# Deep attention: the products of P and V in two halves around the transposes of the keys

## The edit

`values` takes a part. Part 0 waits as before and issues the products of the first two of the four groups of heads; part 1 issues the other two and signals the end of the products. `turn_keys(k + 1)` stands between them.

```diff
-                def values(n):
+                def values(n, part):
...
-                    pe.wait_ge(d_pT, 2 * m + 2)
...
-                    for j in range(PAIRS // 2):
+                    if part == 0:
+                        pe.wait_ge(d_pT, 2 * m + 2)
...
+                    for j in (2 * part, 2 * part + 1):
...
-                    ins.then_inc(d_oT_ps, 1)
+                    if part:
+                        ins.then_inc(d_oT_ps, 1)
...
                     project_queries(k + 1, 1)
-                    values(k - 1)
+                    values(k - 1, 0)
                     turn_keys(k + 1)
+                    values(k - 1, 1)
                     turn_p(k, 0)
```

More of the change, by code:

```diff
@@ L1101, in values @@
                     m = T * l + n
-                    pe.wait_ge(d_pT, 2 * m + 2)
[L1103 to L1109, removed]
-                    for j in range(PAIRS // 2):
+                    if part == 0:
+                        pe.wait_ge(d_pT, 2 * m + 2)
+                        pe.wait_ge(d_vw[n % 2], 64 * T * l + 128 * (n // 2 + 1))
+                        if n:
+                            pe.wait_ge(d_vnext[(n - 1) % 2], 16 * T * l + 32 * ((n - 1) // 2 + 1))
+                            pe.wait_ge(d_xT, m)
+                        if n + 1 < T:
+                            pe.wait_ge(d_v, m + 2)
+                        apart(pe)
+                    for j in (2 * part, 2 * part + 1):
                         for w in range(NQ):
```

## What the kernel has to compute

```python
DEPTH, HEADS, DIM_HEAD, WINDOW = 6, 16, 64, 32
def attn_layer(x, Wqkv, qs, ksc, Wo):
    q, k, v = jnp.split(x @ Wqkv, 3, -1)          # to (b, heads, n, 64)
    q = l2norm(q) * qs
    k = l2norm(k) * ksc
    q = q * cos * scale + rotate_half(q) * sin * scale
    k = k * cos * inv + rotate_half(k) * sin * inv
    out = local_attention(q, k, v)                # window of 32 sees itself and the one before
    return out @ Wo
def local_attention(q, k, v):
    ...
    sim = jnp.einsum('bhwie,bhwje->bhwij', bq, bk2) * QK_SCALE
    sim = jnp.where(mask, -jnp.finfo(sim.dtype).max, sim)
    attn = jax.nn.softmax(sim, -1)
    out = jnp.einsum('bhwij,bhwje->bhwie', attn, bv2)
```

## Baseline

| | before |
|---|---|
| time, median of 3 runs | 4914.65 us (4905.18 to 4916.91) |
| the profiled execution | 4900.16 us, span 4898.4 us |
| PE busy | 4382.4 us (89%) |
| DVE busy | 3355.5 us (69%) |
| ACT busy | 3403.0 us (69%) |
| POOL busy | 2242.2 us (46%) |
| granted TensorE clock, mean | 0.956 |

### One profiled run, no edit

How to read it: one execution, slowest core, us unless ns; L and a number is a source line. 1 busy time by engine, 2 the same in 40 slices (tenths; PEclk the granted TensorE clock), 3 DMA queues, 4 the chain that set the end, 5 groups by cost and what they waited for, 6 DMA issues and landing times.

```text
span 4898.4 us, 169315 instructions
## 1 busy us (share of the span) xinstructions
PE 4382.4 (89%) x68987; PEld 3042.4 (62%) x68987; DVE 3355.5 (69%) x6986; ACT 3403.0 (69%) x9956; POOL 2242.2 (46%) x1185
## 2 busy tenths in 40 slices
PE   6999987759999799998899988999889998899986
PEld 4888864436666566665566665666656666566664
DVE  5777776567777477774677756777557775577765
ACT  4666642338888388884688856888658886488872
POOL 0000000026666266662566635666346664366652
PEclk9999988879999899999999998999989999999998
DMA  1000000012222022221222211222112222022221
GB/s 55 1 2 2 1 19 0 0 30 65 69 70 68 29 62 70 64 71 36 59 69 65 72 45 50 67 68 71 54 34 70 71 65 70 23 71 66 69 66 49
DMA packets 167610, 243.73 MB, mean 50 GB/s; under 512 B 41180, under 2 KB 65440, under 8 KB 165664
## 3 DMA queue, kind: packets, MB, share of 16 engines
q1 hardware_dynamic: 166816, 232.71, 17.9%
HBM read 27.06 MB, written 4.19 MB: 6 GB/s over the span
## 4 chain that ended last, share of the span: by engine, by line
PE 42%; ACT 24%; issue 12%; DVE 3%; POOL 2%; ACTq 0%; DVEq 0%; DMA 0%; POOLq 0%; SPq 0%
PE ps L1016 13%; ACT arena L1262 11%; PE ps L1116 8%; PE ps L1082 8%; ACT arena L1246 4%; ACT arena L1225 3%; ACT arena L1287 3%; PE ps L1205 3%; PE ps L1190 3%; PE ps L1191 3%; PE ps L1079 2%; ACT arena L1274 1%; PE ps L1054 1%; PE ps L1126 1%; ACT XT L1281 1%
## 5 line engine op out<-in xcount | busy, mean ns | idle before, releaser
L1262 ACT ACTIVATE arena<-ps,arena 128x64 f32<-128x64 f32 x3072 | 1197.3, 418 | 256.1 <-DVE arena L1394 256.0
L1016 PE MATMUL ps<-Wqkv,XS 128*128 128x512 f32 x2304 | 1222.2, 633 | 70.0 <-ACT XT L1281 36.3
L949 POOL TENSOR_TENSOR arena<-arena 128x1024 f32<-128x1024 f32 x192 | 452.1, 2355 | 882.9 <-DVE arena L1357 882.9
L1262 ACT ACTIVATION_READ_ACCUMULATOR arena<-ps,arena 128x1 f32 x3072 | 673.3, 219 | 0.0
L937 POOL TENSOR_TENSOR arena<-arena,half 128x16 f32<-128x16 f32 x192 | 563.0, 2932 | 126.4 <-ACT arena L1262 112.4
L929 POOL TENSOR_TENSOR arena<-arena,half 128x16 f32<-128x16 f32 x192 | 556.7, 2899 | 75.5 <-DVE arena L1368 75.5
L1016 PEld LDWEIGHTS ps<-Wqkv,XS 128*128 128x128 f32 x2304 | 375.5, 195 | 289.2 <-issue 219.9
L1116 PEld LDWEIGHTS ps<-arena 64*64 64x64 f32 x24576 | 392.4, 136 | 212.4 <-issue 211.9
L1365 DVE TENSOR_REDUCE floored<-arena 128x16 f32<-128x1024 f32 x384 | 466.7, 1215 | 78.1 <-ACT arena L1225 77.8
L1116 PE MATMUL ps<-arena 64*64 64x32 f32 x24576 | 422.2, 221 | 73.7 <-issue 68.4
L1082 PEld LDWEIGHTS ps<-arena 64*32 64x32 f32 x24576 | 364.8, 107 | 181.2 <-issue 180.1
(11 more groups left out here) (182 smaller groups left out, 7943.0 us busy)
## 6 DMA issues: line engine op xcount, KB each, us to landing
arena<-arena SPq DMA_DIRECT2D x1152, 128.0 KB
arena<-arena SPq DMA_DIRECT2D x768, 64.0 KB, 2.1
Wqkv<-in_L_ffn_Wqkv SPq DMA_DIRECT2D x7, 1536.0 KB, 6.6
Wo<-in_L_ffn_Wo SPq DMA_DIRECT2D x7, 512.0 KB, 7.4
X<-in_L_attn_x SPq DMA_DIRECT2D x4, 512.0 KB, 6.1
out_x<-X SPq DMA_DIRECT2D x8, 256.0 KB, 2.3
out_x<-arena SPq DMA_DIRECT2D x8, 256.0 KB, 2.2
W<-in_L_ffn_W SPq DMA_DIRECT2D x6, 341.0 KB
```

Of the source, the lines that this page charges most:

```text
L949: nc.gpsimd.tensor_tensor(out=D_qk[:, 0, :], in0=D_t1[:, 0, :], in1=D_t2[:, 0, :], op=ALU.add).then_inc(d_q, 1)
L1016: return nc.tensor.matmul(ps[:, 2 * j + c, :], XS[:, n * P:n * P + P], Wqkv[:, at], start=True, stop=True)
L1262: ins = nc.scalar.activation(D_p[:, 64 * at:64 * at + 64], ps[:, 6 + e, 64 * c:64 * c + 64], ACT.Exp, bias=D_bias[:, at:at + 1], scale=D_r ...
```

## A guess before measuring

The prediction took a ring through four engines, closed once per deep attention tile, to set the pace: 4915 us plus 325 us for 186 longer turns, less 50 us of hidden TensorE idle time, about 5190 us, between 5110 and 5270.

## Timing with the edit

The kernel now needs 3.8% more time.

The changed kernel takes 5096.64 us (5093.37 to 5102.52), the kernel before 4909.91 us beside it: a ratio of 1.0382 with a 95% interval of 1.0361 to 1.0403, 187 us slower. The forecast had the sign and missed the size: 5190 us, with 5110 as its lower end.

The account below looks back on a forecast made before the run.

Parts of the forecast that it names:

- the first half would end before the keys are scaled: TensorE, deep attention tile: first half of the products ends at about 4042.9, scaled keys ready at 4043.57; transposes gain at most 0.29 us.
- ScalarE's store of the output: ScalarE, 1.01 us, ahead of the store of the keys in program order; could start only after transposes and second half.
- a tile would take 17.05 to 17.1 us: Deep attention tile after the change: 9.35 + 1.09 + 1.04 + 1.01 + 4.56 us, 1.75 us more than before.
- the one tile that it had read: Steady deep attention tile of the kernel before, GpSimd start at 4034.22 to its next start: 15.33 us, taken for 186 turns.
- idle time of TensorE that would hide: TensorE's 57.7 us idle ahead of the products without a releaser; most should hide once TensorE waits each tile, credited as 50 us.
- the ring: Deep attention, once per tile through GpSimd, VectorE, TensorE, ScalarE and back to GpSimd: claimed 15.33 us before, 17.05 us after.

## Afterwards

### Why the prediction missed

**The main cause of the measured slowdown.** With the second half of the products and the store of the output put between the transposes of the keys and the store of the keys, one ring of waits (GpSimd's norms, the scaled keys, their transposes, second half of the products, store of the output, store of the keys, exponentials, GpSimd again) became 17.11 us long and sets nearly every tile of 128 tokens; before, a tile took 16.01 us in the mean. Without most of the second half of the products (56 of 64 matmuls) the changed kernel ran at 1.0025 of the kernel before, in place of 1.0382; without the first half, about as much work on the same engine, it ran at 1.0433; with the store of the output cut to a quarter at 1.0144. Both pieces that the change moved in front of the keys are in the path, and the piece left ahead of the transposes isn't.

**What held.** The prediction said that the first half would end before the keys are scaled, so that the transposes gain next to nothing (TensorE waits 0.64 us for the keys), that ScalarE's store of the output, issued ahead of the store of the keys, would then hold the keys up, and that a tile would take 17.05 to 17.1 us. It takes 17.11. That it fits to 0.06 us is partly luck: from its start to the store behind it, the second half takes 1.20 us and not 1.04, while the transposes before it and the store of the output cost 1.03 and 0.91 us up to the next start and not 1.09 and 1.01.

**The step that failed.** The prediction took the one tile that it had read, 15.33 us, as the tile before in all its 186 turns (31 in each of six layers, 1.75 us more each, 325 us) and credited 50 us for idle time of TensorE that would hide, read from the list of waits. The mechanism was right; this credit was mis-sized. Before, only 76 of 180 tiles were that short: the mean was 16.01 us, so the kernel before spent 0.68 us a tile, or 122 us in 180 tiles, above the short tile. Nearly all of it went when the ring took over. With 122 us in place of 50, the measured 1.78 us more a turn (17.11 less 15.33) and 180 turns (the first of each layer, 20.9 us, doesn't change), 1.78 x 180 - 122 gives 198 us, beside 187 measured. The credit came from one line of the list of waits, the gaps ahead of or within the products in five of the six layers (57.7 us). Over all six that line has 68.4 us, with the gaps at the transposes of the keys (14.6 us) and the scores (8.4 us) the list has 91.4 us, and what shows only as a longer run of matmuls is not in it, as in the scores of one long tile, which spanned 1.48 us in place of 1.10. The length of the tiles holds all of it.

**A smaller slip in the same place.** The prediction said that the ring sets the pace of the kernel before. The tile that it read had TensorE 0.29 us behind the keys: with nearly all products left out most full-clock tiles of before took about 15.14 us, so short tiles are held by TensorE by 0.2 us, and the long ones show gaps on TensorE at full clock. The kernel before waits for TensorE, the changed one for the ring.

**Left open.** Why TensorE has gaps without a releaser. They shrink from 68.4 to 8.6 us at the products with the same matmuls once TensorE waits for others in every tile. The run meant to test this, with one more projection for TensorE, ran into a clash of VectorE and GpSimd (a 0.17 us operation took 2.31 us) and decided nothing. The traces narrow it down. In 11 of the 30 places of a layer the tile is over 15.9 us in all six layers, which run the same code, and these are 66 of the 80 long tiles. And the gaps go with the arrival of TensorE's instructions, which come in packets of 16 KB on a DMA queue of their own:

```profile
q8 instruction: 551, 9.03, 0.8%
```

(packets, MB, share, kernel before). With 56 matmuls and 56 weight loads fewer in each of 192 tiles there are 467 packets, 256 of these instructions to a packet. Of the 103 pauses in the kernel before that are over 0.25 us from one matmul's start to the next within one run of scores or products, 91 us in all, every one ended 1.19 to 1.61 us after such a packet had come in, where a moment picked at random lies so in about 8% of cases. So TensorE had most likely run out of instructions. No run changed their supply, and why the packets come too late in some places and not in others stays open.

### What to carry to other kernels

Where a software pipeline closes a ring through several engines, list what stands between a value and its use in the program order of every engine on the way: work moved behind one operation on TensorE also moves each later engine's in-order wait for that work, and here it put 1.1 us of products and 1.0 us of a store in front of the keys. And take the price of a turn from the mean distance of one instruction to its next occurrence over a whole layer, not from one tile: 15.33 us was the tile looked at, 16.01 us the mean.

### What had not been expected of the hardware

Less work on TensorE brought a lower clock in two of the three kernels with products left out. In the changed kernel without the first half of the products, TensorE waited some 1.7 us for the keys in each tile, and 23 of 180 tiles had a lower mean granted clock: one at 0.82 of full speed took 19.46 us where those at 1.00 mostly took 17.11. In the kernel before with nearly all products left out it waited 1.65 us in the mean, and 63 tiles were slower, such as one of 16.75 us at 0.90 against 15.14. With most of the second half left out of the changed kernel, TensorE waited 0.66 us for the keys and 0.55 us for the output, and no tile was under 0.98. The Trainium skill, page "TensorE: Matmul & The Clock Gate", Part 1, has two levels, 1.2 and 2.4 GHz, and ties them to how busy the engine has been; these tiles, means between the two levels in kernels with more idle TensorE, agree.

With one projection more on TensorE, VectorE's multiplication of 128 x 8 numbers, both inputs in SBUF, came to start just behind GpSimd's addition of 128 x 1024 and took 2.31 us in place of 0.17, ending within 0.02 us of it. The Trainium skill, page "SBUF — State Buffer", section "Who interferes with whom", says of the port pair that these two engines share: "Issue order, not op shape, decides who blocks." The rows agree: the smaller operation, issued second, waited the larger one out. With the store of the keys ahead of the store of the output it was the other way round: GpSimd's norm, started 0.02 us behind a VectorE multiplication of 0.69 us, took 3.44 us in place of 2.91. But not every such meeting costs time. In one tile of the kernel before, the norm starts at 4034.22, the same multiplication 0.19 us behind it, and both keep their 2.91 and 0.69 us:

```profile
4034.41 0.69 DVE L1405 TENSOR_TENSOR arena<-arena 128x512 f32<-128x512 f32 x1
```
